# A turned norm stored for the next ffn, overlapped phase borders, and a new order of the mixer's stages

## The edit

The gate's turned norm is stored to DRAM (`n3`, `n5`) beside x, and the next phase loads it in place of computing statistics, norm and turn again. In the last ffn its fp16 high half is taken by ScalarE and the low half by GpSimd (before by VectorE). The block that loads the first weights is folded into the attention phase: the first batch is requested right after the angles, and the splitting of the weights stands in VectorE's list after the first statistics. The next layer's weights are loaded during the attention phase, into the place of the rope table, once the last projections have read it. The block that scales the expert weights is folded into the two phases that use them. The mixer has a new slot table.

```diff
-def attention_phase(nc, q_in, rope_in, x3_out, w, cnt_acc):
+def attention_phase(nc, ins, x3_out, n3_out, w, cnt_acc, later):
...
+                sp.dma_start(ang, ins["angles"]).then_inc(S["angles_in"], 16)
+                sp.dma_start(x8[:, 0:NT, :], ins["q"][0].rearrange("(t p) d -> p t d", p=P)).then_inc(S["x_in"], 16)
+                sp.dma_start(w["ident"][:], ins["ident"]).then_inc(S["ident_in"], 16)
+                for n in given:
+                    sp.dma_start(given[n], ins[n]).then_inc(S["loaded"], 16)
+                sp.dma_start(w["rope"][:], ins["rope"]).then_inc(S["rope_in"], 16)
                 for i in range(ITERATIONS):
+                    if i == BATCH + 1:
+
+                        sp.wait_ge(S["pair_free"], 4 * NG * BATCH)
+                        for dst, src in later:
+                            sp.dma_start(dst, src).then_inc(S["later"], 16)
...
+                    if is_old(i):
+
+                        sp.wait_ge(S["xnT"], 2 * i + 2)
+                        sp.dma_start(n3_out[i - 3], xnTo[:, :]).then_inc(S["n_out"], 16)
...
+                        if i == 0 and q == AT["aggr1"] + 1:
+                            weights()
...
 MIXER_AT = {
-    "wo": 3, "out": 4, "stats_gate": 4, "xn_gate": 5, "turn_gate": 10, "gate": 11, "top": 11,
-    "variants": (0, 9, 14, 21), "chunks": (4, 11, 26, 34), "states": (7, 10, 29, 34), "chunks_rest": (9, 11, 32, 39),
-    "products": (9, 12, 30, 42), "own": (1, 2, 21, 27), "own_p": (0, 5, 10, 35), "turn_y": (11, 18, 35, 41),
-    "gated": (12, 22, 36, 47), "squares": (15, 22, 37, 40), "mean": (18, 31, 40, 44), "mean_read": 50, "stats": 1,
-    "xn": 4, "turn": 5, "experts": (10, 12, 13, 17, 19, 22, 29, 30), "sumT": 33, "y": 34, "stats2": 39, "xn2": 39,
-    "turn2": 42, "project": (2, 3, 4, 8), "gates": 10, "shift": 9, "soft": 10, "steps": 13, "norm_bc": 7, "sums": 21,
-    "angles": 26, "weights": 27, "rotate": 30, "diagonal": 44, "diagonal_p": 31, "bt": 35, "scores": 39, "mask": 46,
+    "wo": 3, "out": 4, "stats_gate": 4, "xn_gate": 6, "turn_gate": 9, "gate": 10, "top": 10,
+    "variants": (0, 8, 13, 19), "chunks": (4, 10, 24, 41), "states": (7, 9, 34, 41), "chunks_rest": (8, 10, 39, 44),
+    "products": (8, 11, 35, 48), "own": (1, 6, 19, 32), "own_p": (0, 5, 11, 43), "turn_y": (12, 17, 43, 46),
+    "gated": (12, 20, 44, 49), "squares": (15, 21, 44, 46), "mean": (17, 38, 45, 48), "mean_read": 53,
+    "experts": (9, 11, 12, 15, 17, 20, 34, 35), "sumT": 40, "y": 41, "stats2": 44, "xn2": 44, "turn2": 46,
+    "project": (2, 3, 4, 8), "gates": 9, "shift": 8, "soft": 9, "steps": 12, "norm_bc": 7, "sums": 19, "angles": 24,
+    "weights": 26, "rotate": 35, "diagonal": 48, "diagonal_p": 40, "bt": 43, "scores": 44, "mask": 49,
 }
...
                         if ffn is not None:
-                            if q == AT["stats"]:
-                                dve.wait_ge(S[f"x_in{ffn % 2}"], 16 * (ffn // 2 + 1))
-                                statistics(x[:, ffn % 2], 0, S["var"])
...
-                            if q == AT["xn"]:
-                                normalise(x[:, ffn % 2], 0, "shift", upto("shift", ffn, 1), S["xn"])
-                            if q == AT["turn"]:
-                                turn(ffn, 1)
...
-                                mm(ps[:, e % 2, :], ew["w"][:, e, :], xnT[:, 0, :], start=True, stop=True).then_inc(S["ex"], 1)
+                                mm(ps[:, e % 2, :], ew["w"][:, e, :], xe[:, ffn % 2, :], start=True, stop=True).then_inc(S["ex"], 1)
...
-    AHEAD, OUT = 8, 2
+    AHEAD, OUT = 4, 2
...
-                    if b < BATCH:
-                        expert(b, 0)
-                        if b + 2 < BATCH:
-                            statistics(b + 2)
-                        expert(b, 1)
-                        if b + 1 < BATCH:
-                            low(b + 1)
+                    if b < BATCH:
+                        expert(b, 0)
+                        expert(b, 1)
...
                 def high(b):
-                    act.wait_ge(S["xT"], all_of("xT", b))
-                    a.copy(xnh[:, b % 2], ps[:, 4 + b % 2, :]).then_inc(S["xnh"], 1)
+                    act.wait_ge(S["n_in", b % AHEAD], 16 * (b // AHEAD + 1))
+                    if b >= 2:
+                        act.wait_ge(S["ex"], all_of("ex", b - 2))
+                    a.copy(xnh[:, b % 2], xT[:, b % AHEAD, :]).then_inc(S["xnh"], 1)
...
+                def low(b):
+                    pool.wait_ge(S["xnh"], all_of("xnh", b))
+                    g.tensor_tensor(xnl[:, b % 2], xT[:, b % AHEAD, :], xnh[:, b % 2], ALU.subtract).then_inc(S["xnl"], 1)
...
-                        if e == 1 and b + 1 < BATCH:
-                            turn(b + 1)
-                        if e == 5 and b:
+                        if e == 7 and b:
                             turn_sum(b - 1)
...
-            w = load_layer0(nc, layer0, ins, cnt_acc)
-            attention_phase(nc, ins["q"], ins["rope"], x3, w, cnt_acc)
-        w = load_layer1(nc, ctx, ins)
+            w = layer0_tiles(nc, layer0, shared[:, :].rearrange("p (c g n) -> p c g n", c=4, g=NG))
+            attention_phase(nc, ins, x3, n3, w, cnt_acc, [(layer1[n], ins[n]) for n in LAYER1])
...
-        expert_weights(nc, "e1_", w, cnt_acc, ew)
-        mixer_phase(nc, x3, x5, w, ew, cnt_acc)
-        expert_weights(nc, "e2_", w, cnt_acc, ew, LAST_SCALE, True)
-        last_ffn_phase(nc, x5, out, w, ew)
+        mixer_phase(nc, x3, n3, x5, n5, w, ew, cnt_acc)
+        last_ffn_phase(nc, x5, n5, out, w, ew, cnt_acc)
```

More of the change, by code:

```diff
@@ L134, in attention_phase @@
                  "pv", "den", "norm", "wo", "x2", "v", "dve", "x_out", "ones",
-                 "xnh", "xnl", "v_ps", "prs", "dn", "dd", "o", "shift", "rope_in")
+                 "xnh", "xnl", "v_ps", "prs", "dn", "dd", "o", "shift", "rope_in", "later", "n_out",
+                 "angles_in", "ident_in", "loaded", "angles", "sin", "start", "weights")
         S = {n: ctx.enter_context(nc.semaphore("a_" + n)) for n in names}
@@ L142, in attention_phase @@
         assert nums[-1] - nums[0] + 1 == len(nums)
+        first, second = (pr[:, k].rearrange("p t n -> p (t n)") for k in range(2))
+        full = {"wq": first[:, 0:1024], "wk": first[:, 1024:1024 + 2 * KVD], "wv": second[:, 0:KVD]}
+        wo2 = second[:, 512:1536].rearrange("p (g c d) -> p g c d", g=NG, c=2)
+        ang = second[:, 1536:2048].rearrange("p (c d) -> p c d", c=4)
+        red, turns = (xnTo[:, 256 * k:256 * k + 256].rearrange("p (c d) -> p c d", c=2) for k in range(2))
+        given = {"wq": full["wq"].rearrange("p (g c n) -> p g c n", g=NG, c=2),
+                 "wk": full["wk"].rearrange("p (c n) -> p c n", c=2), "wv": full["wv"], "wo": wo2,
+                 **{n: w[n][:] for n in ("gwT", "gate_b", "iota")}}
         AT = ATTENTION_AT
@@ L351, in _, with wait, weights @@
                 ONES_AT = (AT["aggr1"] + 1, AT["turn1"], AT["ffn"], AT["squares"], AT["aggr2"] + 1, AT["turn2"])
+                def wait(ins):
+                    dve.wait_ge(S["dve"], mark(ins))
+                def weights():
+                    dve.wait_ge(S["loaded"], 16 * len(given))
+                    wait(v.tensor_tensor(w["wo"][:, :, :], wo2[:, :, 0, :], wo2[:, :, 1, :], ALU.add))
+                    v.tensor_scalar(w["wo"][:, :, :], w["wo"][:, :, :], 1.0 / W_SCALE, None, ALU.mult)
+                    for name, f in full.items():
+                        flat = {"wq": "p g c n -> p (g c n)", "wk": "p c n -> p (c n)", "wv": "p n -> p n"}[name]
+                        h, l = (w[name][:, c].rearrange(flat) for c in range(2))
+                        wait(v.tensor_scalar(f, f, W_SCALE, None, ALU.mult))
+                        wait(v.tensor_copy(h, f))
+                        ins = v.tensor_tensor(l, f, h, ALU.subtract)
+                    ins.then_inc(S["weights"], 1)
+                v.memset(w["ones"][:, :], 1.0)
+                v.memset(cnt_acc[:, :], 0.0)
+                v.memset(w["minus_half"][:, :], -0.5).then_inc(S["start"], 1)
+                dve.wait_ge(S["angles_in"], 16)
+                wait(v.tensor_tensor(red, ang[:, 0:4:2, :], ang[:, 1:4:2, :], ALU.add))
+                wait(v.tensor_scalar(red[:, 0, :], red[:, 0, :], float(np.pi) / 2, None, ALU.add))
+                reduce_angle(v, wait, red, turns).then_inc(S["angles"], 1)
                 stats_done, div_done = [0], [0]
@@ L401, in transposed @@
                     for hf in halves(i):
+                        if hf == 1 and lap == 1 and i > 3:
+                            act.wait_ge(S["n_out"], 16 * (i - 3))
                         dst = xnTn[:, :] if hf == 0 else xnTo[:, :]
@@ L528, in low @@
                                     hi[:, p // NG, p % NG, :], ALU.subtract).then_inc(S["lo"], 1)
+                pool.wait_ge(S["start"], 1)
                 for i in range(ITERATIONS):
@@ L577, in ffn @@
                 def ffn(i, k):
+                    if i == 0 and k == 0:
```

(161 more changed lines are left out.)

98 lines of the change are left out of this document (51 added, 47 removed).

## The program it belongs to

```python
x = L0_attn_q                                            # (16, 512, 128)
x = x + 0.5 * L0_ffn(layernorm(x))                       # sqrt((x cos T)^2 + (x sin P)^2)
x = x + L0_attn(layernorm(x))                            # 16 heads, rope, softmax
x = x + 0.5 * L0_ffn(layernorm(x))
x = x + 0.5 * L1_ffn(layernorm(x))
x = x + L1_attn(layernorm(x))                            # a state-space mixer, chunks of 128
x = x + 0.5 * L1_ffn(layernorm(x))

def L1_ffn(x):
    gate = einsum('bsd,ed->bse', x, gate_w) + gate_b
    _, idx = top_k(gate, 2)
    counts = zeros(8).at[idx.reshape(-1)].add(1.0)       # over all batches and tokens
    expert_out = relu(einsum('bsd,ehd->bseh', x, expert_w) + expert_b)
    return einsum('bseh,e->bsh', expert_out, counts) / idx.size
```

## Baseline

| | before |
|---|---|
| median of 3 runs | 2628.72 us (2628.07 to 2629.76) |
| the profiled execution's own time | 2626.98 us |
| its span in the profile | 2625.2 us |
| TensorE (PE) busy | 2217.7 us (84%) |
| VectorE (DVE) busy | 1855.0 us (71%) |
| ScalarE (ACT) busy | 1458.5 us (56%) |
| GpSimd (POOL) busy | 1453.0 us (55%) |
| mean granted TensorE clock | 0.948 |

### Its profile

How to read it: one execution, slowest core, us unless ns; L and a number is a source line. 1 busy time by engine, 2 the same in 40 slices (tenths; PEclk the granted TensorE clock), 3 DMA queues, 4 the chain that set the end, 5 groups by cost and what they waited for, 6 DMA issues and landing times. The chain is left out here.

```text
span 2625.2 us, 39867 instructions
## 1 busy us (share of the span) xinstructions
PE 2217.7 (84%) x13956; PEld 1037.1 (40%) x13956; DVE 1855.0 (71%) x4540; ACT 1458.5 (56%) x2779; POOL 1453.0 (55%) x1312
## 2 busy tenths in 40 slices
PE   2689988988988998998898984689999999998487
PEld 1223323323323332332332322356656666665343
DVE  5777776776777777777677732378778877787487
ACT  2166566566566656656656662465565565654164
POOL 2365665665666566566556540355565655555266
PEclk9799999999999999999999996799999999999699
DMA  3221112112111111211211101000000000000121
GB/s 112 53 47 45 37 37 53 32 32 51 37 37 41 45 37 33 57 25 39 51 37 26 44 5 44 6 13 9 13 13 9 17 9 13 13 5 5 35 58 45
DMA packets 73286, 86.91 MB, mean 33 GB/s; under 512 B 9216, under 2 KB 59520, under 8 KB 72960
## 3 DMA queue, kind: packets, MB, share of 16 engines
q1 hardware_dynamic: 73088, 84.37, 12.8%
HBM read 21.16 MB, written 12.58 MB: 13 GB/s over the span
## 5 line engine op out<-in xcount | busy, mean ns | idle before, releaser
L320 DVE TENSOR_REDUCE mS<-ps 128x1 f32<-128x512 f32 x1024 | 676.9, 681 | 301.8 <-PE ps L655 297.5
L452 ACT ACTIVATE pr<-ps 128x512 f32<-128x512 f32 x1024 | 585.7, 597 | 388.0 <-PE ps L639 368.1
L518 POOL TENSOR_TENSOR prs<-pr 128x512 f32<-128x512 f32 x384 | 488.0, 1291 | 247.5 <-ACT pr L452 247.5
L639 PE MATMUL ps<-qst,kst 97*128 97x512 f16 x1024 | 396.8, 391 | 54.0 <-ACT pr L452 52.8
L655 PE MATMUL ps<-kst,qst 96*128 96x512 f16 x1024 | 400.0, 392 | 37.2 <-DVE mS L320 26.4
L677 PE MATMUL ps<-pr,vt 128*32 128x512 f32 x2048 | 278.7, 617 | 0.0
L639 PEld LDWEIGHTS ps<-qst,kst 97*128 97x128 f16 x1024 | 99.0, 98 | 418.1 <-ACT pr L452 308.1
L522 POOL TENSOR_TENSOR terms<-terms 128x512 f32<-128x512 f32 x128 | 162.9, 1272 | 88.7 <-DVE terms L313 88.7
L313 DVE TENSOR_TENSOR terms<-ps,rope 128x512 f32<-128x512 f32 x256 | 173.2, 678 | 35.0 <-POOL lo L527 29.9
L527 POOL TENSOR_TENSOR lo<-terms,hi 128x512 f16<-128x512 f32 x128 | 148.4, 1159 | 76.9 <-ACT hi L432 76.9
L655 PEld LDWEIGHTS ps<-kst,qst 96*128 96x128 f16 x1024 | 101.0, 99 | 151.3 <-DVE mS L320 81.3
(11 more groups left out here) (264 smaller groups left out, 4558.2 us busy)
## 6 DMA issues: line engine op xcount, KB each, us to landing
qst<-hi SPq DMA_DIRECT2D x128, 128.0 KB, 2.4
kst<-hi SPq DMA_DIRECT2D x128, 128.0 KB, 2.4
qst<-lo SPq DMA_DIRECT2D x64, 128.0 KB, 2.4
kst<-lo SPq DMA_DIRECT2D x64, 128.0 KB, 2.4
x<-in_q SPq DMA_DIRECT2D x16, 256.0 KB, 2.8
rope<-in_rope SPq DMA_DIRECT2D x1, 4096.0 KB, 12.6
x<-yold SPq DMA_DIRECT2D x16, 256.0 KB, 2.5
m_x<-x SPq DMA_DIRECT2D x16, 256.0 KB, 2.8
```

What stands on the lines that cost most here:

```text
L320: v.tensor_reduce(mS[:, b % 2, t, s:s + 1], ps[:, 2 + n % 2, :], AX, ALU.max).then_inc(S["s_read"], 1)
L452: a.activation(pr[:, s % 2, g, :], ps[:, g % 2, :], ACT.Exp, scale=ATT_SCALE).then_inc(S["exp"], 1)
L518: g.tensor_tensor(prs[:, c, :], pr[:, 0, c, :], pr[:, 1, c, :], ALU.add).then_inc(S["prs"], 1)
L639: mm(ps[:, g % 2, :], kst[:, h, P * kt:P * kt + P], qst[:, h, :], start=True, stop=True).then_inc(S["st"], 1)
```

## Forecast, written ahead of the run

It took TensorE and its handshakes to bound the mixer, and TensorE the last ffn after the change. Savings of 7 + 19 + 10 + 19 + 24 = 79 us gave 2550 us, range 2515 to 2592.

## Measured

Change in run time: -2.5%.

The kernel after takes 2564.05 us (median of 4 runs, 2563.42 to 2564.86) against 2629.12 us before (2628.07 to 2629.76; the median of the three runs above and a fourth). The ratio is 0.9753, with a 95% interval from 0.9736 to 0.9770: 65.1 us less, where 79 were forecast. Its profiled execution took 2563.75 us, with a span of 2562.0 us.

The account below looks back on a forecast made before the run.

Parts of the forecast that it names:

- Last ffn: Final expert loop: loses statistics, norm and turn; TensorE then bounds a batch at 6.3 us, saving 19 us over 16.
- Mixer: Mixer loop: one TensorE turn, its wait and VectorE's statistics go; 1.5 us an iteration, 24 us over 16.
- The rival forecast: New stage order makes in-order engines wait, 4 us or more an iteration, ending near 2640 us; slower given 0.05.
- First border: Layer's loads to mixer's first input: 15 us between loads go, and some 4 us of first batch's norm: 19 us.
- Second border: Before the last ffn's first expert matmul: 11 us between weights and matmul, of which 10 us counted as saved.
- Start: Kernel's beginning: first load moves to the front, VectorE's weight splitting stays ahead of the first residual; 7 us of 18.

## Afterwards

### Why the prediction was right, and where its terms were not

**The main cause.** The whole fell by 65.1 us (2629.12 to 2564.05), and the largest single part, 28.0 of the 63.2 us of the spans, is the last ffn: a batch fell from 7.54 to 5.64 us, mainly because TensorE no longer waits there. It was busy 50.23 of 60.30 us in eight batches before and is busy 56.43 of 56.43 in ten after. Of the 1.9 us a batch, 1.26 is the wait for VectorE's sum of the experts, which is gone, and 0.64 is less work on TensorE. The two borders gave 20.9 and 9.8 us, the start 4.9, and the mixer nothing. The direction was right and the time lies in the range; the sum of 79 us was 14 too high. That it came so near is partly luck, since two terms were off in opposite directions: the mixer gave none of its 24 us, and the last ffn 9 more than forecast. With the other four terms as forecast it would have been 55 us, still inside the range.

**Last ffn: right in kind, mis-sized (19 forecast, 28.0 measured).** The prediction let TensorE bound the loop at 6.3 us a batch, its busy time of before, and so took out neither all of the turn nor TensorE's waits. The turn of the summed experts also moves in the change, from behind the sixth expert to behind the eighth, and the prediction did not count that. With that move alone undone a batch took 7.08 us, the last ffn 122.9 and the kernel 2586.77; with the statistics put back on VectorE, on a batch already in memory, 6.81, 116.4 and 2576.86; with a turn of x put back on TensorE 6.05, 106.3 and 2569.66. The costs a batch (1.44, 1.17 and 0.41 us) sum to 3.0 where the loop gained 1.9, so they overlap and can't be added: of the 28.0 us, undoing the first gives back 22.4 and the second some 13 to 16. The move of the sum's turn was not tried alone in the kernel before; VectorE's 6.7 us of work a batch there would have kept such a batch above 5.64. The step of the low half from VectorE to GpSimd was not tried alone either. It has a price that the prediction did not count: the low half now runs beside VectorE's sum, which takes 1.63 us instead of 0.68.

**Mixer: the failed step (24 us forecast, +0.4 measured).** The prediction took 1.5 us an iteration from "TensorE and its handshakes bound it" and one turn less, though the turn and the wait in its own row come to 0.66 + 0.63 = 1.3. That TensorE is busy 92% of an iteration does not make its work the length of the iteration. With the new order of stages an iteration at full clock takes 47.03 us with the second norm and 47.02 without: TensorE's busy time fell from 42.97 to 42.60 us, and its idle time rose by as much. With the old order the norm was worth 0.5 us at the lower clock (48.25 against 47.78), but of the 13 iterations without it none kept the full clock, where 3 of 11 did before, and the mean only went from 47.83 to 47.74 us. The rival forecast, that the new order would cost 4 us or more an iteration, falls as well: the order alone, in the kernel before, took 2630.84 us against 2627.72 in the same runs (1.0010, 1.0000 to 1.0019), and the old order in the kernel after 2563.10. So neither the norm nor the order changes the mixer by anything that counts, alone or together. The loads and stores of the turned norm were not small beside the traffic of before, as the prediction had it, since the DMA share went from 0.04 to 0.08, but no wait for a load stands among the loop's longest. What sets the 47 us is not isolated. The longest waits of TensorE left in it are for the states that VectorE carries from chunk to chunk, 16.3 us in six iterations against 15.4 before.

**First border: right (19 forecast, 20.9 measured).** From the last attention residual to the mixer's first y took 51.0 us and takes 30.07. The mixer's input is requested at 1618.66 instead of 1638.10 us, which with the 4.8 us of the earlier start taken off is 14.6 us. The rest is for the most part the norm and the turn that no longer stand ahead of the first expert: it follows the request after 2.90 us, where it took 9.68 (1638.10 to 1647.78). No run took these two apart.

**Second border: right (10 forecast, 9.8 measured).** The first expert matmul follows the mixer's last store after 17.23 us instead of 27.07. What stands ahead of it is no longer a load, a norm, a turn and VectorE's low half, but the load of the turned norm and GpSimd's low half, which ends the wait.

**Start: mechanism right, size off (7 forecast, 4.9 measured).** The first batch is requested at 1.18 instead of 18.61 us, but the first residual moves only from 34.33 to 29.45: VectorE's list still holds the splitting of the weights and four fills ahead of it, and the splitting itself begins later, at 11.95 instead of 10.05 us. It waits for the last of its loads, which is requested at 5.94 instead of 4.82 us, behind one load more; that this alone makes it later was not tried. The prediction named the splitting as the limit, and counted neither its later start nor the fills, which run from 21.23 to 29.41 us and end just ahead of the residual.

### What to carry to other kernels

Count a removed operation as time only where its engine has no other wait to fill the gap: in the last ffn TensorE became busy all the time, and there a turn put back cost its 0.41 us a batch in full; in the mixer 0.4 us less work became 0.4 us more idle time. In a diff, look for the small moves of a consumer (here the turn of a sum, two experts later): undoing that one alone gave back 22.4 of the 28.0 us of the last ffn, more than either part of the norm that was put back. An experiment that puts work back must read data that is already there, or it measures a load. Work moved to another engine can slow the engine it was taken from, so look at what will run beside it.

### What the runs showed of the hardware

The mixer's iterations differ in length by 1.0 to 1.6 us within one kernel, though they all do the same work: 46.70 and 48.25 us in the kernel before, 47.02, 47.98 and 48.57 in the kernel after. The short ones are those at the full 2.4 GHz; in the others the mean clock is 0.96. Windows of 2 us in one such iteration of the kernel before show the place: TensorE is busy for 0.92 of 2 us, and in the next 4 us the granted clock is 0.52 and 0.62, so half of full speed, 1.2 GHz, for most of them.

```profile
1914.82:1916.82 2.00, 0.92 (x23) 0.66 (x25) 0.96 (x4) 1.97 (x5) 1.92 (x2) 1.00 0.00 0
1916.82:1918.82 2.00, 2.00 (x20) 0.81 (x24) 1.90 (x15) 1.97 (x3) 1.92 (x2) 0.52 0.03 8
1918.82:1920.82 2.00, 2.00 (x17) 1.67 (x14) 1.93 (x5) 0.84 (x1) 0.86 (x1) 0.62 0.00 0
```

The idle time alone does not tell when this happens. In the next iteration, at 1962.82 us, TensorE is busy for 1.15 of 2 us and 1.77 of the next 2, and the clock stays; so it does later in the iteration shown, at 1932.82 us, behind 0.52 of 2 us. In an iteration of the kernel after 0.92 of 2 us (at 1794.33) leaves the clock full, and it falls to 0.72 and 0.50 behind 0.67 of 2 us (at 1810.33). A difference of half a microsecond in this loop can therefore be read only between iterations at the same clock.

VectorE's sum of the experts, which reads two operands from on-chip memory, became slower in the last ffn without being changed, from 676 to 1629 ns, while its expert step, which reads one operand from the matmul's accumulator banks, kept its 743 to 747 ns. Groups of instructions before (busy us, mean ns):

```profile
L1821 DVE SCALAR_TENSOR_TENSOR f_acc<-f_ps,negb,f_acc 128x512 f32<-128x512 f32 x25 | 18.6, 743 | 6.6 <-PE f_ps L1941 6.6
...
L1828 DVE TENSOR_TENSOR f_acc<-f_acc,f_rl 128x512 f32<-128x512 f32 x8 | 5.4, 676 | 0.0
```

and after:

```profile
L1790 DVE SCALAR_TENSOR_TENSOR f_acc<-f_ps,negb,f_acc 128x512 f32<-128x512 f32 x30 | 22.4, 747 | 2.5 <-PE f_ps L1897 0.4
L1797 DVE TENSOR_TENSOR f_acc<-f_acc,f_rl 128x512 f32<-128x512 f32 x10 | 16.3, 1629 | 2.9 <-POOL f_rl L1870 2.9
```

The timelines show what runs beside the sum. Before, GpSimd has only an operation of 128x4 beside it:

```profile
2531.76 0.68 DVE L1828 TENSOR_TENSOR f_acc<-f_acc,f_rl 128x512 f32<-128x512 f32 x1
...
2531.76 0.73 POOL L1899 TENSOR_TENSOR f_shift<-f_nmean,f_rstd 128x4 f32<-128x4 f32 x1
```

In the kernel after with the statistics put back one batch ahead, the first half of the sum (0.55 us) runs beside one of GpSimd's additions of 128x512, and the sum takes 1.10 us:

```profile
2509.03 1.27 POOL L1883 TENSOR_TENSOR f_rl<-f_rl 128x512 f32<-128x512 f32 x1
...
2509.75 1.10 DVE L1811 TENSOR_TENSOR f_acc<-f_acc,f_rl 128x512 f32<-128x512 f32 x1
```

In the kernel after, all of it runs beside the low half and the addition that follows, which takes 1.73 us where others take 1.26:

```profile
2500.12 1.16 POOL L1862 TENSOR_TENSOR f_xnl<-f_xT,f_xnh 128x512 f16<-128x512 f32 x1
...
2500.20 1.63 DVE L1797 TENSOR_TENSOR f_acc<-f_acc,f_rl 128x512 f32<-128x512 f32 x1 [0.29 <-POOL f_rl L1870]
...
2501.24 1.73 POOL L1867 TENSOR_TENSOR f_rl<-f_rl 128x512 f32<-128x512 f32 x1
```

So the sum is the longer the more of it runs beside a large operation of GpSimd. GpSimd's busy share does not tell this: it is 0.73 before (44.13 of 60.30 us) and 0.72 with the statistics put back (48.79 of 68.11), where the sum took 0.68 and 1.10 us.

The Trainium skill, "GPSIMD Engine Reference", section "Key points", says that GpSimd shares its SBUF interfaces (SBUF is the on-chip memory) with VectorE, with contention for VectorE instructions that are in a 2-port perf mode or have two SBUF inputs. By the second case the sum should slow, and the expert step, with one input from the accumulator banks, is not of that case; the trace agrees, with 1629 and 747 ns. No run took the low half off GpSimd alone, so this rests on what runs side by side in these traces.
